# Two decoder layers with routed experts: statistics moved ahead of the shared product, more places for x and for the expert weights

**Profile.** The page is one execution under the profiler, slowest core; times in us unless marked ns, Lnnn a source line. Parts: engine busy times, 40 slices in busy tenths (PEclk is TensorE's granted clock), DMA queues, the critical chain, the costliest instruction groups (busy, mean ns, idle before and its releaser), DMA issues. The chain is left out here.

```text
span 1769.7 us, 42926 instructions
## 1 busy us (share of the span) xinstructions
PE 1538.5 (87%) x13201; PEld 1217.0 (69%) x13201; DVE 1271.2 (72%) x3517; ACT 1019.4 (58%) x1873; POOL 910.3 (51%) x1013
## 2 busy tenths in 40 slices
PE   7999999977777777999936788888779999999998
PEld 6888888864545444666615677777667777777776
DVE  3999999976565662554426798998766878777775
ACT  3777777754545543333304677777656565656564
POOL 4444444426767672121137677776135555555554
PEclk9999999999999998999967999999889999999999
DMA  2433333445666556887844666666510101010100
GB/s 77 102 99 96 95 95 95 124 150 189 208 205 208 200 188 228 236 249 228 241 118 116 171 199 185 192 202 182 160 47 19 36 19 36 18 36 18 36 12 24
DMA packets 192017, 227.33 MB, mean 128 GB/s; under 512 B 22432, under 2 KB 138784, under 8 KB 191776
## 3 DMA queue, kind: packets, MB, share of 16 engines
q1 hardware_dynamic: 179616, 200.75, 38.3%
q0 software_dynamic: 12288, 25.19, 5.0%
HBM read 121.78 MB, written 87.29 MB: 118 GB/s over the span
## 5 line engine op out<-in xcount | busy, mean ns | idle before, releaser
L1598 POOL TENSOR_TENSOR ff_hl<-probs,ff_hh 128x512 fp32r<-128x512 f32 x128 | 166.6, 1302 | 197.6 <-ACT ff_hh L1302 197.6
L927 POOL DMA_INDIRECT parts<-paged,slot_now x192 | 186.1, 969 | 66.5 <-issue 53.3
L2162 POOL DMA_INDIRECT sorted<-s_xn,s_posu x192 | 186.1, 969 | 64.2 <-issue 56.8
L624 ACT ACTIVATE probs<-probs 128x1024 f32<-128x1024 f32 x128 | 137.3, 1072 | 112.1 <-DVE probs L785 105.1
L464 PE MATMUL bank<-qk,wd 128*128 128x256 f32 x768 | 144.0, 311 | 44.7 <-DVE qk L747 34.3
L490 PE MATMUL bank<-kst,qst 128*128 128x256 f32 x1024 | 164.7, 304 | 7.9 <-DVE probs L785 5.1
L1296 ACT ACTIVATE probs<-bank 128x512 f32<-128x512 f32 x176 | 105.1, 597 | 89.7 <-PE bank L1168 86.5
L464 PEld LDWEIGHTS bank<-qk,wd 128*128 128x128 f32 x768 | 106.3, 195 | 67.5 <-issue 41.4
L490 PEld LDWEIGHTS bank<-kst,qst 128*128 128x128 f32 x1024 | 140.6, 195 | 16.7 <-issue 9.4
L503 PE MATMUL bank<-ident,probs 128*128 128x128 f32 x1024 | 136.6, 277 | 12.7 <-ACT probs L624 11.8
L631 ACT COPY probsT<-bank 128x512 f32<-128x512 f32 x256 | 138.5, 597 | 9.6 <-PE bank L503 5.0
(11 more groups left out here) (275 smaller groups left out, 4292.2 us busy)
## 6 DMA issues: line engine op xcount, KB each, us to landing
kst<-kstage SPq DMA_DIRECT2D x128, 128.0 KB
vals<-vst SPq DMA_DIRECT2D x32, 512.0 KB, 3.5
keys<-kstage SPq DMA_DIRECT2D x32, 512.0 KB, 2.6
kst<-keys SPq DMA_DIRECT2D x128, 128.0 KB
vst<-vals SPq DMA_DIRECT2D x32, 512.0 KB
p_w<-in_wpage SPq DMA_DIRECT2D x62, 257.5 KB, 3.6
paged<-p_y SPq DMA_DIRECT2D x62, 256.0 KB, 3.7
s_xn<-sorted SPq DMA_DIRECT2D x47, 256.0 KB, 3.4
```

The lines of the kernel that those rows point to most:

```text
L624: nc.scalar.activation(mem.probs[:, t, :], mem.probs[:, t, :], ACT.Exp).then_inc(exp_done, 1)
L927: nc.gpsimd.indirect_dma_start(out=mem.parts[:, h.u, t, k, :], out_offset=None, in_=dram["paged"], in_offset=bass.IndirectOffsetOnAxis(ap= ...
L1598: nc.gpsimd.tensor_tensor(hl[b % LAG], hid[:, n], hh[b % LAG].bitcast(F32), ALU.subtract).then_inc(h_lo, 1)
L2162: nc.gpsimd.indirect_dma_start(out=dram["sorted"], in_=xn[:, g % RING, t, :], in_offset=None, out_offset=bass.IndirectOffsetOnAxis(ap=posu ...
```

**Old kernel.**

- median of 3 runs: 1771.03 us
- lowest and highest: 1767.29, 1772.04 us
- profiled execution, its own time: 1771.53 us
- its span: 1769.7 us
- mean granted TensorE clock: 0.969
- TensorE, VectorE, ScalarE, GpSimd busy: 87%, 72%, 58%, 51%
- 560 to 600 us, sort stage: TensorE, VectorE, ScalarE, GpSimd busy: 30.00, 26.48, 19.30, 27.49 of 40 us
- 720 to 760 us, expert stage: the same: 37.15, 22.03, 14.81, 7.41 of 40 us
- DMA share, GB/s in these two stretches: 0.60, 205; 0.82, 244

**Reference program.**

```python
x = x + L0_attention(layernorm(x), ctx)      # 16 heads of 8, keys from ctx, bias by relative position
x = x + L0_experts(layernorm(x))             # the change acts here
x = x + L1_attention(layernorm(x), ctx)
x = x + L1_experts(layernorm(x))

def L0_experts(xt):                          # 8192 tokens, D = 128, 15 experts, best 3 of each token
    scores = softmax(xt @ gate_w.T)
    topk_w, topk_idx = top_k(scores, 3)
    topk_w = topk_w / (sum(topk_w) + 1e-20)
    h = xt @ fc1_w[e].T + fc1_b[e]           # only the chosen experts count
    a = gelu(h[..., F:]) * h[..., :F] * geglu_mult[e]
    y = sum over the chosen e of topk_w * (a @ fc2_w[e].T + fc2_b[e])
    return y + shared_expert(xt)             # the same form, 256 wide, for every token
```

**Patch.** In the sort stage the tile `x` has four places instead of three, its loads run four groups ahead, and VectorE's statistics of group g+2 and the routing of group g+1 stand ahead of the first half of the shared product (`multiply(g, 0)`). In the expert stage the block weights have seven places instead of four (the three new ones in a tile that lies idle there) and are requested six blocks ahead instead of three. The first four blocks' rows and six blocks' weights are requested ahead of the store of the last keys, and near the end the first loads of the second attention stand behind the store and the weight load of their step.

```diff
-    RING = 3
+    RING, XRING = 3, 4
...
-            if h >= RING:
-                sp.wait_ge(added, h - RING + 1)
+            if h >= XRING:
+                sp.wait_ge(added, h - XRING + 1)
             for s, v in x_stored(h):
                 sp.wait_ge(s, v)
-            sp.dma_start(x[:, h % RING], xg[:, h, :, :]).then_inc(x_loaded[h % RING], 16)
+            sp.dma_start(x[:, h % XRING], xg[:, h, :, :]).then_inc(x_loaded[h % XRING], 16)
...
             store(g)
-            if g + RING < FG:
-                load(g + RING)
-        keys["sync"](sp, "store_keys", AG - 1)
+            if g + XRING < FG:
+                load(g + XRING)
...
             if more:
                 route_scores(g + 1)
-            multiply(g, 0)
+            if g + 2 < FG:
+                statistics(g + 2)
             if more:
                 route_top(g + 1)
                 route_marks(g + 1)
-            if g + 2 < FG:
-                statistics(g + 2)
+            multiply(g, 0)
             keys["vector"](dve, "place", now)
...
-    w = sb("w", [P, RING, WROW])
+    w_own = sb("w", [P, RING, WROW])
+    w = [w_own[:, i] for i in range(RING)] + [mem.stage[:, i * WROW:(i + 1) * WROW] for i in range(WRING - RING)]
...
         sp.wait_ge(chain, LISTED)
-        for n in range(RING - 1):
+        for n in range(3):
             load_weights(n)
         sp.wait_ge(*sort_done["padded"])
         for s, v in sort_done["sorted"]:
             sp.wait_ge(s, v)
-        for n in range(RING + 2):
+        for n in range(RING):
+            load(n)
+        for n in range(3, WRING - 1):
+            load_weights(n)
+        rest_of_keys(sp)
+        for n in range(RING, RING + 2):
             load(n)
         for n in range(PAGES):
             if n + RING + 2 < PAGES:
                 load(n + RING + 2)
+            if n:
+                store(n - 1)
+            if n + WRING - 1 < PAGES:
+                load_weights(n + WRING - 1)
             if n == PAGES - RING:
                 beside("sync", sp)
-            if n:
-                store(n - 1)
-            if n + RING - 1 < PAGES:
-                load_weights(n + RING - 1)
         store(PAGES - 1)
```

More of the change, by code:

```diff
@@ L1747, in expert_sort @@
     x_loaded, scattered, stored = ([sem(f"{n}{i}") for i in range(k)] for n, k in
-                                   (("x_loaded", RING), ("scattered", RING), ("stored", 2)))
+                                   (("x_loaded", XRING), ("scattered", RING), ("stored", 2)))
     ln_chain, ln_scale, xn_ready = sem("ln_chain"), sem("ln_scale"), sem("xn_ready")
@@ L1756, in expert_sort @@
                   yT_ready=yT_ready, y_back=y_back, y_ready=added, xT_done=xT_done, xT_ready=xT_ready)
-    x = sb("x", [P, RING, FT, D])
+    x = sb("x", [P, XRING, FT, D])
     xn = sb("xn", [P, RING, FT, D])
@@ L1802, in sync @@
                 sp.dma_start(mem.stage[:, 0:P], dram["tri"]).then_inc(tables, 16)
-                for h in range(RING):
+                for h in range(XRING):
                     load(h)
@@ L1986, in statistics @@
         def statistics(h):
-            i = h % RING
-            dve.wait_ge(x_loaded[i], 16 * (h // RING + 1))
+            i = h % XRING
+            dve.wait_ge(x_loaded[i], 16 * (h // XRING + 1))
             if h:
@@ L2007, in normalise @@
             for t in range(FT):
-                last = nc.vector.tensor_scalar(xn[:, i, t, :], x[:, i, t, :], mv[:, t, 0:1], rstd[:, t:t + 1],
+                last = nc.vector.tensor_scalar(xn[:, i, t, :], x[:, h % XRING, t, :], mv[:, t, 0:1], rstd[:, t:t + 1],
                                                ALU.subtract, ALU.mult)
@@ L2088, in add_residual @@
             nc.vector.tensor_tensor(xnew[:, g % 2].rearrange("p t d -> p (t d)"), tail[:, :],
-                                    x[:, g % RING].rearrange("p t d -> p (t d)"), ALU.add).then_inc(added, 1)
+                                    x[:, g % XRING].rearrange("p t d -> p (t d)"), ALU.add).then_inc(added, 1)
         if at is not None:
@@ L2172, in expert_sort, with expert_pages @@
     return dict(sync=sync, tensor=tensor, scalar=scalar, vector=vector, gpsimd=gpsimd), done
-def expert_pages(nc, ctx, held, mem, dram, sort_done):
+def expert_pages(nc, ctx, held, mem, dram, sort_done, rest_of_keys):
     def sem(name):
@@ L2181, in sb @@
         return held.enter_context(nc.sbuf_tensor("p_" + name, shape, dt))
-    RING, YRING = 4, 3
+    RING, YRING, WRING = 4, 3, 7
     tables, constants_in = sort_done["tables"]
@@ L2187, in expert_pages @@
     x_loaded, w_loaded, stored = ([sem(f"{n}{i}") for i in range(k)] for n, k in
-                                  (("x_loaded", RING), ("w_loaded", RING), ("stored", YRING)))
+                                  (("x_loaded", RING), ("w_loaded", WRING), ("stored", YRING)))
     w_scaled = sem("w_scaled")
@@ L2239, in load_weights @@
         def load_weights(n):
-            if n >= RING:
-                sp.wait_ge(y_ready, ONE + n - RING + 1)
-                sp.wait_ge(hidden, TWO + n - RING + 1)
+            if n >= WRING:
+                sp.wait_ge(y_ready, ONE + n - WRING + 1)
+                sp.wait_ge(hidden, TWO + n - WRING + 1)
             row = sp.value_load(rows[0:1, n:n + 1], min_val=0, max_val=(EXPERTS[0] - 1) * P)
-            sp.dma_start(w[:, n % RING], dram["wpage"][bass.ds(row, P), :]).then_inc(w_loaded[n % RING], 16)
+            sp.dma_start(w[n % WRING], dram["wpage"][bass.ds(row, P), :]).then_inc(w_loaded[n % WRING], 16)
         def store(n):
@@ L2278, in gate @@
         def gate(n):
-            pe.wait_ge(w_loaded[n % RING], 16 * (n // RING + 1))
+            pe.wait_ge(w_loaded[n % WRING], 16 * (n // WRING + 1))
             pe.wait_ge(xT_ready, ONE + n + 1)
@@ L2282, in gate @@
                 pe.wait_ge(act_done, TWO + n - 1)
-            nc.tensor.matmul(gate_ps[n % 2], w[:, n % RING, 0:P], xT[n % 2][:], start=True, stop=True)\
+            nc.tensor.matmul(gate_ps[n % 2], w[n % WRING][:, 0:P], xT[n % 2][:], start=True, stop=True)\
                 .then_inc(gate_done, 1)
@@ L2288, in up @@
                 pe.wait_ge(hidden, TWO + n - 1)
-            nc.tensor.matmul(up_ps[n % 2], w[:, n % RING, P:2 * P], xT[n % 2][:], start=True, stop=True)\
+            nc.tensor.matmul(up_ps[n % 2], w[n % WRING][:, P:2 * P], xT[n % 2][:], start=True, stop=True)\
                 .then_inc(up_done, 1)
@@ L2298, in down @@
                 last = nc.tensor.matmul(y_ps[n % 2][:, t * P:(t + 1) * P], hid[:, n % 2, t * P:(t + 1) * P],
-                                        w[:, n % RING, 2 * P:3 * P], start=True, stop=True)
+                                        w[n % WRING][:, 2 * P:3 * P], start=True, stop=True)
             last.then_inc(down_done, 1)
@@ L2326, in activate @@
                 act.wait_ge(hidden, TWO + n - 1)
-            nc.scalar.activation(activated[:, n % 2], gate_ps[n % 2], ACT.Gelu, bias=w[:, n % RING, WBIAS:WBIAS + 1])\
+            nc.scalar.activation(activated[:, n % 2], gate_ps[n % 2], ACT.Gelu, bias=w[n % WRING][:, WBIAS:WBIAS + 1])\
                 .then_inc(act_done, 1)
@@ L2374, in multiply @@
         def multiply(n):
-            dve.wait_ge(w_loaded[n % RING], 16 * (n // RING + 1))
+            dve.wait_ge(w_loaded[n % WRING], 16 * (n // WRING + 1))
             dve.wait_ge(up_done, TWO + n + 1)
@@ L2379, in multiply @@
                 dve.wait_ge(down_done, ONE + n - 1)
-            nc.vector.scalar_tensor_tensor(hid[:, n % 2], up_ps[n % 2], w[:, n % RING, WBIAS + 1:WBIAS + 2],
+            nc.vector.scalar_tensor_tensor(hid[:, n % 2], up_ps[n % 2], w[n % WRING][:, WBIAS + 1:WBIAS + 2],
                                            activated[:, n % 2], ALU.add, ALU.mult).then_inc(hidden, 1)
@@ L2386, in copy_y @@
                 dve.wait_ge(stored[n % YRING], 16 * (n // YRING))
-            bias = w[:, n % RING, WBIAS + 3:WROW].unsqueeze(1).to_broadcast([P, FT, D])
+            bias = w[n % WRING][:, WBIAS + 3:WROW].unsqueeze(1).to_broadcast([P, FT, D])
             nc.vector.tensor_tensor(y[:, n % YRING], y_ps[n % 2][:, :].rearrange("p (t d) -> p t d", t=FT), bias, ALU.add)\
@@ L2420, in scale @@
         def scale(n):
-            pool.wait_ge(w_loaded[n % RING], 16 * (n // RING + 1))
-            nc.gpsimd.tensor_scalar(w[:, n % RING, 2 * P:3 * P], w[:, n % RING, 2 * P:3 * P],
-                                    w[:, n % RING, WBIAS + 2:WBIAS + 3], None, ALU.mult).then_inc(w_scaled, 1)
+            pool.wait_ge(w_loaded[n % WRING], 16 * (n // WRING + 1))
+            nc.gpsimd.tensor_scalar(w[n % WRING][:, 2 * P:3 * P], w[n % WRING][:, 2 * P:3 * P],
+                                    w[n % WRING][:, WBIAS + 2:WBIAS + 3], None, ALU.mult).then_inc(w_scaled, 1)
         for n in range(PAGES):
@@ L2470, in decoder_kernel @@
         f0, x2_ready = expert_sort(nc, ctx, held, mem, dram, x1, x2, x1_ready["group"], keys, keys_done, listing)
-        p0, paged, page_list = expert_pages(nc, ctx, held, mem, dram, x2_ready)
```

(2 more changed lines are left out.)

**Outcome.** New time over old: 0.973, so faster.

The kernel after takes 1720.93 us (median of 4 runs, 1720.11 to 1724.64) against 1770.05 us before; the ratio is 0.973, with a 95% interval of 0.9708 to 0.9752.

A forecast was written before the change was run, and what follows sets the result against it. The prediction took GpSimd, pacing with VectorE, to bound the sort stage, and GpSimd alone afterwards. Sort stage 21, last load 7 and other weights 7 made 35 us off 1771: 1736 us, between 1727 and 1752.

The forecast's parts named there:

- GpSimd's wait of 1.62 us vanishes and the period falls from 17.85 to 16.24: Sort stage: variance comes at least 4 us earlier, so GpSimd's 1.62 us wait per group goes; period 16.24 us.
- GpSimd and VectorE paced together: Sort stage, before the change: GpSimd paces with VectorE, one period per group of 512 tokens being 17.85 us.
- The second half of the forecast's argument: Sort stage: statistics (about 1.5 us) fit VectorE's 2.76 us gap, marks come about 2 us earlier, VectorE's loop falls below 16.24.
- The sort stage gives 21 us: Sort stage: 14 groups, each about 1.5 us shorter, give 21 us.
- The early first rows give little, since they wait for the last scatter: Start of the expert stage: requesting the first rows early gains little, as they wait for the last scatter.
- Weights six ahead give 7 us of 8.5: Expert stage: fifteen TensorE waits for block weights make 8.5 us, of which 7 are counted as gained.
- The late last load gives 7 of its 9.0 us: Expert stage, last block: issuing its weight load before the second attention's first loads gains 7 of a 9.0 us wait.
- The way to be slower that was named: Sort stage: later shared product delays TensorE and ScalarE, 1 us more per period; with crowded expert transfers 1778 us; slower 0.02.

**Why the prediction was right about the direction and too small in size.**

**The main cause.** The reordering of VectorE's work in the sort stage gave more than half of the 49 us. With the old order put back alone, the period of a group went from 16.24 to 17.85 us, the stage took 291.4 instead of 264.0 us, 27.4 more, and the kernel 1751.88 instead of 1720.93. The new order needs the fourth place of x for this: with three places the kernel took 1773.28 us. The other large part is the lead of the expert weights: with requests three blocks ahead instead of six, 59 blocks took 15.9 us more.

**What failed.** Two terms of the sum were too small. The sort stage was counted at 21 us, by its period alone, and gave 29.7, as its end was left out; the weights were counted at 7 of 8.5 us, from TensorE's idle time, and gave 14.1.

**GpSimd's wait of 1.62 us vanishes and the period falls from 17.85 to 16.24.** This was right to the hundredth: the rstd operations stand 16.24 us apart after, and VectorE waits for GpSimd now. But the forecast said that GpSimd and VectorE paced together, and that is too loose. With the statistics ahead of the routing but behind the product, the variance stood earlier in the order than before, and a group took 18.7 us: GpSimd waited 3.0 us at a time instead of 1.6. The loop through VectorE, TensorE and ScalarE set the 17.85; GpSimd's wait showed only by how much that loop was slower. The second half of the forecast's argument was the one that mattered: statistics in VectorE's 2.76 us gap and marks that come earlier. With the gap filled and the routing left behind the product the period was 16.45; with both it was 15.2 to 15.3 where GpSimd did not hold it.

**The sort stage gives 21 us.** The stage gave 29.7. Fourteen periods of 1.61 make 22.5, near the 21, and from the first scatter to the last it was 23.5 us less (279.8 to 256.3). The rest, 6.2 us, lies at the end of the stage, which the sum did not hold. From the last scatter to the first transpose of the next stage it was 13.9 us before and 7.7 after. Of these 6.2 us, 2.0 belong to the place of the last key store (9.7 us with the store alone put back) and 3.7 to VectorE's order (11.4 us with the order alone put back), since its loop now ends ahead of GpSimd's last scatter (the last sum starts 3.1 us before it, where it was 1.2 behind). The last 0.5 is not settled.

**The early first rows give little, since they wait for the last scatter.** This step failed. The timeline of the kernel before had the last scatter issued at 673.70 and the first row load at 684.68, behind the last key store (679.81) and three weight loads (681.20 to 683.78). SyncE waited 3.2 us there for ScalarE's last keys, and not for the scatter. What ended last was SyncE's queue behind the last sum and the last keys. Only in the kernel after is the scatter's landing the last to come, by 0.3 us. The price of the store itself was 2.0 us.
**Weights six ahead give 7 us of 8.5.** This term was sized at half of what it was: 59 blocks took 193.8 us before and 179.8 after, 14.1 less. The 8.5 us were the total of TensorE's fifteen short waits, and such a row understates a delay. In one late block before, the row says 0.43 us of idle, while its gate product started 0.59 us late against the usual 3.05 us and took 0.10 longer (timeline of TensorE before, this block and the next):

```profile
739.18 0.60 PE L2275 MATMUL bank<-ident,s_xn 128*128 128x128 f32 x4
740.21 1.12 PE L2283 MATMUL bank<-o_sb,p_w 128*128 128x512 f32 x2 [0.43 <-DMA p_w<-in_wpage]
...
742.92 0.60 PE L2275 MATMUL bank<-ident,s_xn 128*128 128x128 f32 x4
743.36 1.02 PE L2283 MATMUL bank<-xcT,p_w 128*128 128x512 f32 x2
```

In the next block the product starts 0.44 us behind the start of the transposes, though these are recorded as 0.60 long: their recorded end hides 0.16 us of such a wait. With the lead cut to three blocks alone, the row said 11.0 us and the blocks had lost 15.9. The Trainium skill says on the page "Perfetto Trace Analysis", section "Tensor Engine Instruction (MATMUL, LD_WEIGHTS)", that TensorE's end time in the profile is estimated from the size of the instruction and an SBUF delay; the 0.60 against 0.44 us here agree. The pitch of the blocks, 193.8 us for 59 against a clean 3.05 each, had the 14 us in it.

**The late last load gives 7 of its 9.0 us.** It gave 6.6. Before, that load was issued at 892.38, behind the second attention's first loads; after, it is six blocks ahead. As forecast, the stores of the last blocks now stand behind those loads, and the last output waits for its place: 5.64 us, the one wait of VectorE for `paged<-p_y` in the stage. The load's place in the queue gave most of it: with the lead cut to three blocks and the load still ahead of the second attention's, the last two blocks took 11.1 us, 4.4 less than before. The other 2.2 lie in how long that last output waited for its place (7.8 us there), and between kernels with the same expert stage the two blocks took 8.7 to 10.5 us.

**The way to be slower that was named**, the shared product now standing behind the routing, did not come true. The product starts 4.5 us behind the subtraction that feeds the exponentials, where it was 3.0, and the period still fell to GpSimd's 16.24. The danger lay in the fourth place of x: with three places and the new order the kernel took 1773.28 us, no faster than before, since the statistics at the head of VectorE's order waited 3.2 to 4.9 us for x in 13 groups.

**The sum.** 21 + 7 + 7 = 35 were forecast for 29.7 + 14.1 + 6.6 = 50.4 us of these three parts in the trace. What was missed is 8.7 in the sort stage and 7.1 in the weights. What is left of the 51.4 us between the two spans are 1.4 us ahead of the first block's output and small shifts of 1.7 and 2.0 us ahead of the first scatter and behind the first gather. The 1.4 does not come from the lead of the weights, as it is there with three blocks ahead too (7.6 us). It goes with the clock of the first products (timeline of TensorE, before, then after):

```profile
689.80 1.91 PE L2283 MATMUL bank<-xcT,p_w 128*128 128x512 f32 x2
691.51 1.91 PE L2289 MATMUL bank<-xcT,p_w 128*128 128x512 f32 x2
```

```profile
658.20 1.65 PE L2288 MATMUL bank<-xcT,p_w 128*128 128x512 f32 x2
659.69 1.02 PE L2294 MATMUL bank<-xcT,p_w 128*128 128x512 f32 x2
```

In 690 to 692 us before, the granted clock was 0.50, the lower of its two levels (1.2 of 2.4 GHz); in 658 to 660 us after, it was 0.64. TensorE had been idle for 8.4 us ahead of the first transpose before, and for 6.2 after.

**What to carry to other kernels.**

When one engine waits a little for another in every period, find out which loop is the slower one before the wait is priced: the wait is the difference of the two loops, and an engine that got its input earlier in the other's order waited longer here (3.0 instead of 1.6 us). Price late loads by the pitch of the blocks against the clean pitch, not by the waiting engine's row, which said 8.5 us for 14.1. And an instruction moved to the head of an in-order queue needs its own input earlier as well: in the sort stage the reordering gave 27 us with a fourth buffer, and without one the stage was 22 us longer than before the change.

**What the runs showed of the hardware that was not expected.**

The two changes in the sort stage are worth nothing apart: the fourth place under the old order leaves the period at 17.85 us, the new order with three places makes it 19.3, and together they give 16.24. With three places a load of x took 3.9 us to land (median); one was issued at 574.80, its statistics could have started at 575.40, and they waited until 578.65. So what decides here is whether the load is requested more than its landing time ahead.

The transfers of the expert stage were not at a limit at 238 GB/s and a share of 0.81: with requests further ahead they ran at 256 GB/s and 0.85, and no wait for them was left. Before, the weight load into TensorE waited 18 times for such a transfer in 59 blocks, 12.8 us in all: a transfer landed in 3.6 us (median, 6.9 at most) and one issued at 699.35 had its first use due at 702.9, 3.5 us later; the product started at 703.48.

A stall also costs behind itself. After the 9.0 us wait for the last weights before, the granted clock of the stretch 899 to 907 us was 0.62, so part of it ran at the lower level, and the two gate products took 2.08 us where they take 1.02 with a granted clock of 1.00 (841 to 846 us after) (timeline of TensorE before, then after):

```profile
899.32 2.08 PE L2283 MATMUL bank<-o_sb,p_w 128*128 128x512 f32 x2 [8.97 <-DMA p_w<-in_wpage]
```

```profile
843.35 1.02 PE L2288 MATMUL bank<-o_sb,stage 128*128 128x512 f32 x2
```
